# One-head attention: the next batch's rows transposed ahead of the scores, projections moved between scores and transposed weights

**Profile.** One profiled execution on the slowest core, in us unless ns is written; L12 is line 12 of the kernel. 1 busy time (PEld: TensorE's weight loads), 2 busy tenths in 40 slices (PEclk: granted clock), 3 DMA queues, 4 the chain that ended last, 5 costly groups with the idle time before them and its releaser, 6 DMA issues. The chain is left out here.

```text
span 2502.5 us, 36537 instructions
## 1 busy us (share of the span) xinstructions
PE 2233.6 (89%) x13750; PEld 1759.3 (70%) x13750; DVE 959.0 (38%) x2244; ACT 762.2 (30%) x1729; POOL 496.9 (20%) x650
## 2 busy tenths in 40 slices
PE   4999889998889999996899599999976999998794
PEld 2565578996778899995565488899864666564673
DVE  5555252225433211105565422222224545565433
ACT  1444411221222232231456211111111454555121
POOL 3410001440000222211120112111201121120173
PEclk9999989998989999998899599999996999999697
DMA  7662204883121588765672411112115656761166
GB/s 153 103 85 34 73 22 138 269 277 116 42 95 50 177 270 271 261 232 118 80 87 28 183 49 67 68 68 106 67 69 63 78 73 75 90 73 44 62 192 199
DMA packets 128658, 288.17 MB, mean 115 GB/s; under 512 B 18945, under 2 KB 86789, under 8 KB 117734
## 3 DMA queue, kind: packets, MB, share of 16 engines
q1 hardware_dynamic: 113286, 248.74, 41.5%
q0 software_dynamic: 15200, 37.12, 4.6%
HBM read 207.28 MB, written 31.06 MB: 95 GB/s over the span
## 5 line engine op out<-in xcount | busy, mean ns | idle before, releaser
L1622 PE MATMUL L2f_pU<-L2f_tileT,L2f_weights 128*128 128x256 f32 (+1 forms) x1536 | 285.2, 347 | 2.6 <-DVE L2f_tileT L1707 2.6
L1622 PEld LDWEIGHTS L2f_pU<-L2f_tileT,L2f_weights 128*128 128x128 f32 x1536 | 254.9, 192 | 30.8 <-DVE L2f_tileT L1707 3.2
L847 DVE TENSOR_REDUCE L3a_negmax<-L3a_pN 128x2 f32<-128x512 f32 (+1 forms) x256 | 156.1, 621 | 157.1 <-PE L3a_pN L645 84.4
L1718 DVE TENSOR_TENSOR L2f_hidden<-L2f_gate,L2f_pU 128x256 f32<-128x256 f32 (+1 forms) x192 | 72.4, 377 | 328.7 <-ACT L2f_gate L1986 328.7
L1635 PE MATMUL L1f_pY<-L1f_weights,L1f_hidden 128*128 128x256 f32 x880 | 196.1, 379 | 0.0
L1991 ACT ACTIVATE L1f_hidden<-L1f_pU,L1f_weights 128x128 f32<-128x128 f32 (+1 forms) x304 | 109.5, 411 | 280.4 <-PE L1f_pU L1622 280.4
L1635 PEld LDWEIGHTS L1f_pY<-L1f_weights,L1f_hidden 128*128 128x128 f32 x880 | 164.9, 190 | 21.1
L959 ACT ACTIVATE L3a_probsT<-L3a_pT 128x512 f32<-128x512 f32 (+1 forms) x256 | 136.8, 547 | 84.9 <-PE L3a_pT L675 44.2
L1622 PE MATMUL L1f_pU<-L1f_tileT,L1f_weights 128*128 128x128 f32 (+1 forms) x960 | 142.1, 306 | 0.0
L1635 PE MATMUL L2f_pY<-L2f_weights,L2f_hidden 128*128 128x256 f32 x640 | 142.0, 379 | 0.0
L1986 ACT ACTIVATE L2f_gate<-L2f_pU 128x256 f32<-128x256 f32 (+1 forms) x192 | 66.8, 348 | 239.3 <-PE L2f_pU L1622 239.3
(11 more groups left out here) (671 smaller groups left out, 3989.0 us busy)
## 6 DMA issues: line engine op xcount, KB each, us to landing
L1f_weights<-in_L1f_w SPq DMA_DIRECT2D x32, 1028.0 KB, 6.9
L1f_weights<-in_L1f_w SPq DMA_DIRECT2D x32, 1024.0 KB, 7.3
L0f_weights<-in_L0f_w SPq DMA_DIRECT2D x33, 768.0 KB, 5.4
L2f_weights<-in_L2f_w SPq DMA_DIRECT2D x8, 2048.0 KB, 7.9
L0f_weights<-in_L0f_w SPq DMA_DIRECT2D x33, 384.0 KB, 4.9
L3a_q<-L3a_partsq SPq DMA_DIRECT2D x96, 128.0 KB, 4.7
L3a_k<-L3a_partsk SPq DMA_DIRECT2D x96, 128.0 KB, 7.3
L3f_weights<-in_L3f_w SPq DMA_DIRECT2D x32, 384.0 KB, 3.9
```

What stands on the lines that cost most here:

```text
L847: nc.vector.tensor_reduce(negmax[b % 2][:, qt, h0:h0 + 2], pN[n % 2][:, :, 0:keys], AX.X, ALU.max, negate=True).then_inc(max_ready, 1)
L1622: last = nc.tensor.matmul(pU[q % NB][:, half, 0:n], w[:, at:at + P], rows, start=(c == 0), stop=(c == KC - 1))
L1718: nc.vector.tensor_tensor(hid[u.i % 2][:, g, 0:n], gate[q % 2][:, 0:n], pU[q % NB][:, 1, 0:n], ALU.mult).then_inc(h_ready, 1)
```

**Old kernel.**

| what | value |
|---|---|
| time, median of 3 runs (lowest to highest) | 2499.82 us (2498.41 to 2505.97) |
| time of the profiled execution | 2504.16 us, span 2502.5 us |
| first and last batch's scores start | 625.75 and 716.63 us |
| TensorE's waits in the first batch | 0.57 us before the transposed weights, 0.53 us before the query projection |
| TensorE busy and granted clock, 625 to 649 us | 20.96 of 24 us, 1.00 |
| the same, 649 to 674 us | 21.03 of 25 us, 0.86 |
| the same, 674 to 699 us | 21.30 of 25 us, 0.86 |
| VectorE and ScalarE busy, 649 to 674 us | 10.86 and 5.22 us |

**Computes.**

```python
def _L1_xattn_ref(x1, x2, x3, mask, Wq, Wk, Wv):   # x1 = layernorm(x), x2 = x3 = context
    q = jnp.einsum('bsd,hd->bsh', x1, Wq)
    k = jnp.einsum('bsd,hd->bsh', x2, Wk)
    v = jnp.einsum('bsd,hd->bsh', x3, Wv)
    scale = 1.0 / jnp.sqrt(jnp.float32(H))
    scores = jnp.einsum('bqh,bkh->bqk', q, k) * scale
    weights = jax.nn.softmax(scores + mask, axis=-1)
    out = jnp.einsum('bqk,bkh->bqh', weights, v)
    return out
...
x = x + _L1_xattn_ref(_layernorm(x, axis=-1), ctx_1024, ctx_1024, mask, Wq, Wk, Wv)
```

**Patch.** TensorE transposes the rows of batch b+1 before the scores of b, and the query and key projections each move up by one place: the queries before the first transposed weights, the keys between the first and the second. VectorE copies the transposed rows before it masks the scores, copies the keys straight after the maxima, and takes the statistics of the batch before only then. ScalarE copies the queries before the first transposed weights.

```diff
             def batch(b, par, last):
                 pe.wait_ge(q_copied, b + 1)
                 pe.wait_ge(k_copied, b + 1)
+                if not last:
+                    project_x(b + 1, 1 - par)
                 scores(b, par, 0)
                 scores(b, par, 1)
                 if not last:
-                    project_x(b + 1, 1 - par)
+                    project_q(b + 1, 1 - par)
                 transpose_probs(b, 0)
                 if not last:
-                    project_q(b + 1, 1 - par)
+                    project_k(b + 1, 1 - par)
                 transpose_probs(b, 1)
-                if not last:
-                    project_k(b + 1, 1 - par)
                 pe.wait_ge(v_copied, b + 1)
                 weighted(b, par, 0)
...
             def batch(b, par, last):
                 first = is_int(b) and b == 0
+                if not last:
+                    copy_xT(b + 1)
+                mask_and_max(b, par, 0)
+                mask_and_max(b, par, 1)
+                if not last:
+                    copy_k(b + 1, 1 - par)
                 if not first:
                     v.wait_ge(o_scaled, QT * b)
-                mask_and_max(b, par, 0)
-                mask_and_max(b, par, 1)
-                if not first:
                     token_stats(nc, k, (b - 1) * QT)
                 if not last:
-                    copy_xT(b + 1)
-                    copy_k(b + 1, 1 - par)
                     if not (is_int(b) and b == B - 2):
                         normalise(b + 2, par)
                 take_output(b, 0)
...
             def batch(b, par, last):
                 probabilities(b, 0)
                 probabilities(b, 1)
-                copy_probsT(b, 0)
                 if not last:
                     copy_q(b + 1, 1 - par)
+                copy_probsT(b, 0)
                 copy_probsT(b, 1)
```

**After the run.** New time over old: 0.991, so faster.

| | before | changed |
|---|---|---|
| median (lowest to highest), 6 runs each | 2500.0 us (2497.03 to 2509.21) | 2482.44 us (2477.23 to 2484.24) |
| profiled execution: time, span | 2504.16, 2502.5 us | 2483.71, 2482.0 us |
| first batch's start to last batch's scores | 90.88 us | 66.60 us |
| VectorE busy, 649 to 674 us | 10.86 us | 14.24 us |

The ratio of the runs on record is 0.991, with a 95% interval of 0.9893 to 0.9928: faster by 0.7 to 1.1%. The quotient of the two medians is 0.993. VectorE is busier in the window from 649 to 674 us because more batches fall into it. "First batch's start" is its first own matmul, the scores before and the transposed rows after the change; between it and the scores of the last batch lie seven periods.

The account below looks back on a forecast made before the run. The prediction took layer 1's attention to be bound by TensorE: seven periods of 10.15 us, 71 us in place of 91, save 20 us, giving 2480 us, between 2474 and 2489 us.

Parts of the forecast that it names:

- the query projection would cover the wait for the exponential: Layer 1 attention, each batch but the last: 1.7 us of query projection fills TensorE's wait for the exponential.
- the other copies have slack: Layer 1 attention: the copies other than VectorE's 0.67 us copy of the transposed rows can come later without delaying anything.
- the clock would stay at its upper level: TensorE in layer 1 attention: with no wait of more than 0.2 us, the granted clock keeps its upper level.
- the period would be 10.0 to 10.3 us: Layer 1 attention, per batch: seven periods of 10.15 us make 71 us in place of 91, 20 us less.
- VectorE's copy would put off the exponential by 0.7 us: Each batch: the 0.67 us copy ahead of masking moves the exponential's start from 2.42 to about 3.1 us.
- the wait of 0 to 0.2 us ahead of the transposed weights: Each batch: the query projection ends about 3.9 us after the start, so the weights' transposes wait 0 to 0.2 us.
- waits might keep the clock low for most of the stage: Slower rival: VectorE late with copy and masking, periods of nearly 20 us, kernel about 2545 us; chance of slower 0.02.
- the clock dips might stay: Half success in layer 1 attention: dips stay at 1.8 us per batch, kernel 2490 us; no chance of its own given.

**Why the prediction held, and which terms were off.**

2480 us was forecast, between 2474 and 2489 us, and 2482.4 us measured, against 2500.0 us before.

**The main cause.** The attention of layer 1 is bound by TensorE, and before the change TensorE stood still twice in each batch, 0.57 to 0.75 us for the first exponential and 0.53 to 1.31 us for VectorE's copy of the next batch's transposed rows, after which it ran the next projections at its lower clock in five of seven batches (the query projection took 2.71 to 3.15 us instead of 1.9). With the rows transposed and copied first and the query projection in the place of the wait, it never waits in the first seven batches, the clock is 1.00 throughout, and seven periods take 66.60 us instead of 90.88: 24.3 us. Of these, 8.4 us are clock: with the old order kept and the waits filled with useless transposes, the seven periods took 82.45 us at a clock of 1.00. The other 15.9 us are the waits themselves: 12.5 us of idle time as the rows show it, and 3.4 us lost at its edges, as told below. The deciding piece is when VectorE copies: with that one copy put back behind the masks and all else as changed, the stage took 90.62 us and the kernel 2505.4 us, against 2501.6 us for the kernel before beside it.

**That the query projection would cover the wait for the exponential: right.** The transposed weights start with no idle time ahead of them. With the rows still transposed and copied first, but both projections back in their old places, a wait of 1.0 to 1.1 us stood there, and the seven periods took 75.40 us. That the other copies have slack held too: VectorE waited 2.45 us for the key projection before it could copy the keys.

**That the clock would stay at its upper level: right, but the reason was too simple.** The prediction tied the upper level to waits of no more than 0.2 us. The old order with its waits filled shows that the dips hang on TensorE's standing still. They do not follow each wait, though, and need not be so short: one wait of 1.0 to 1.1 us per batch (rows first, projections in their old places) left the clock at 1.00 in all batches. In the kernel before, two waits of 0.68 to 0.75 and 1.10 to 1.30 us were followed by a fall in five batches, but the second batch, with 0.64 and 1.31 us, ran at full clock, and so did the first. One wait of 1.95 to 1.97 us (VectorE's copy put back) was followed by a fall in five batches of seven. What sets these apart is not shown. The Trainium skill tells, in "TensorE: Matmul & The Clock Gate", section "A second HAM failure mode: psum-queue depth-cycling", of another kernel in which TensorE idled briefly between groups of matmuls, often enough for the clock to swing between its two levels. The traces of the kernel before and of the one with the copy put back agree, with a query projection of 2.71 to 3.15 us and of 2.45 to 3.68 us in the batches with a fall; the trace with one 1.0 us wait per batch, 1.89 us in every batch, did not swing.

**That the period would be 10.0 to 10.3 us: too long, it is 9.51 us.** This is the first term that was mis-sized. The 10.0 us came from the first period of before, 11.10 us less its two waits of 0.57 and 0.53 us. But the idle time that a row shows is not the whole of a wait in these traces. Without one, the next matmul starts before the last one's end (the changed kernel's query projection ran from 646.89 to 648.78 us, the next group began at 648.61); after one, that overlap is lost, and the group behind the wait takes longer (a query projection at full clock 1.99 to 2.00 us and not 1.89). So a wait costs about 0.25 us more than its bracket: 11.10 - 9.51 = 1.59 us for two waits shown as 1.10. Of the 0.64 us by which the forecast's 10.15 us are too long this is 0.49; the rest is the allowance for waits that did not come. For the same reason the five later periods of the kernel before, 13.45 to 13.73 us, lost 3.9 to 4.2 us each to waits and clock, where the prediction had 3 to 3.5. Counting starts gives the period straight away: a group of the size of the scores takes 1.73 us to the start of what follows, five such groups (the scores, three projections and the weighted values, which run as two halves) are 8.65 us, and the transposes add 0.44 and twice 0.22 us, together 9.53 us, 9.51 us as the average of seven batches. The saving in the stage was therefore 24.3 us where 20 were forecast.

**That VectorE's copy would put off the exponential by 0.7 us: the second mis-sized term.** The full 0.67 us was added to the chain. Measured, the exponential starts 647.41 - 644.72 = 2.69 us after the batch's start, where it was 2.42 us before: 0.3 us. Two things were left out of the term and nearly met. The transposed rows now come first and put the scores back by 0.44 us. And VectorE makes its copy while TensorE computes the first scores, when it would otherwise have waited for them: the mask starts 1.08 us after the scores' start where it was 1.24. So the exponential starts 0.44 - 0.16, about 0.3 us, later, counted from the batch's start, and the wait of 0 to 0.2 us ahead of the transposed weights did not come.

**What hid both errors.** The stage gained 24.3 us, the profiled executions differ by 20.5 us and the medians by 17.6 us. In the two traces 2.5 us were lost in the last feed-forward stage, whose code is unchanged, where the clock came back later (0.52 against 0.82 in ten like microseconds). That the time landed within 3 us of the forecast is in part luck: a stage gain forecast 4 us too small met a loss elsewhere that was not forecast. How large that loss is, the runs do not settle: the 95% interval of the ratio allows a gain of 18 to 27 us, which includes the stage's 24.3. Whether the later stages lose systematically by the shift or only by chance is open too; the same stretch of later work took 1601.6 to 1607.4 us in six traces. The changed kernel, which reaches it first, had the longest, but the shortest is in the middle of the order, so no rule is seen. What each median leaves beside its kernel's traced stage is 2409 to 2411 us for the kernel before, the same with its waits filled and the changed one with both projections put back, and 2415 to 2416 us for the changed kernel, the one with the key projection alone put back behind the second transposed weights and the one with VectorE's copy put back. No run shows where these 5 us come from.

**That waits might keep the clock low for most of the stage, 2545 us: did not come.** Even with the copy put back, the closest to it, five batches were at the lower level for part of their work and the stage was no longer than before.

**That the clock dips might stay, 2490 us: did not come.** Their price was close: with the copy put back a batch with a dip took 13.42 us and one without 11.75, so 1.7 us where 1.8 was taken. Seven times 1.8 us on top of 2480 would be nearer 2493 us than 2490.

**What to carry to other kernels.**

When an in-order engine stands still twice in a loop, look for work of the next round that is ready at the start of this one and whose result another engine can fetch while it would itself be waiting: here one 0.68 us copy ahead of the masks was the condition for all 24 us of the stage. Price a full TensorE loop by start-to-start times, not by taking the shown idle times off a period with gaps, and judge the clock's share by filling the waits with useless work. A change of one stage of a long kernel of as little as 0.25 us per batch can be read in the trace of one execution, while the medians carry several microseconds from elsewhere.

**What was not expected of the hardware.**

Useless work made the kernel faster: ten more 128x128 transposes in each of seven batches took the kernel from 2501.6 to 2492.0 us (ratio 0.9955, 0.9940 to 0.9969). The stage's share of this, 8.4 us, is the clock's alone. And a single wait of 1.0 to 1.1 us per batch of 10.8 us was free of clock loss, while two waits of about 0.7 and 1.1 to 1.3 us in one batch were followed by a fall in five batches of seven.
